# One explicit list of products over seven early PSUM banks, with the first q and k product done pass by pass

### What does this kernel compute?

```python
xn = layernorm(x)                                    # 1024 x 256
# attention: 16 heads of 16; q, k rotated, phi = elu + 1; b = clip(sigmoid(xn @ Wg + bg), 0.8, 0.9995)
S = S * b + phi_k[:, None] * v[None, :];  z = z * b + phi_k          # for each token in turn
y = (phi_q @ S) / (phi_q . z + 1e-6);     attn = y @ Wo + bo
# experts: two top-8 lists over 64 keys each, the best 8 of the 64 pairs, among 512 experts
p  = softmax(best 8 pair scores)
ew = silu(xn . down_embed[indices]) * p;  experts = sum of ew * up_embed[indices]
mlp = (silu(xn @ gate_w) * (xn @ up_w)) @ down_w                     # inner width 1024
out = x + attn + mlp + experts
```

### Which lines change?

The fixed front and the period are replaced by one written list, with tables that say after which entry each other piece of work stands. The front does three qk products as their input arrives, then all eight v products; the queries, the routing scores and the fourth qk product move into the list. The first fourteen entries use seven banks, the later ones three. The first qk product does its high by high pass before the remainders of the weights and of the input are needed. Half of the normalisation moves from ScalarE to VectorE, the high part of the qk weights from GpSimd to ScalarE, and the remainder of the v and routing weights from GpSimd to VectorE. The mask of a group becomes one VectorE instruction, and GpSimd multiplies it by one more factor. The product with the down weights gets a bank of its own, and VectorE adds it to the output by itself. The copies of the input arrive as contiguous blocks, the first weights directly after the first block, the down-embedding earlier, and into the tile of the recurrence's output.

```diff
-FRONT = 4
-START, PERIOD = 6, 6
...
+FRONT = 3
+ORDER_TEXT = """h0 k3 r0 g0 r1 g1 t0 u0 u1 t1 h1 g2 g3 h2 h3 u2 g4 u3 k4 g5 u4 k5 u5 g6 u6 g7 u7 k6 d0 d1 d2 p0 o0 p1 k7 p2 o1
+o2 g8 p3 h4 d3 u8 u9 g9 h5 h6 h7 u10 g10 o3 u11 g11 g12 g13 g14 u12 u13 u14 g15 u15 p4 d4 o4 p5 p6 d5 d6 o5 o6 p7 d7 o7"""
+KINDS = {"k": "qk", "h": "h", "g": "gate", "u": "up", "r": "queries", "t": "routing", "p": "pT", "d": "down", "o": "last"}
+ORDER = [(KINDS[w[0]], int(w[1:])) for w in ORDER_TEXT.split()]
+Z_AT = (11, 13, 22, 26, 33, 38, 45, 53)
+T_AT = (16, 20, 25, 29, 37, 42, 50, 56)
+MANY_BANKS = 14
+AT = dict(best0=5, best1=8, best_at0=10, best_at1=13, best_pairs=13, mark_pairs=15, indices=15, match_x=18, sums=20, rank_y=(18, 24, 25, 29), prob_mask=(30, 31, 32, 34, 39, 41, 46, 50), pair_sums=10, exponents=9, weigh=17, count_x=20, scale_xw=28, prob=(31, 32, 33, 37, 42, 45, 46, 52), bias=(19, 28, 39, 48), window=19, gate_decay=0, beta_T=4, scan=2, decay_T=6, dec=5, keep=2, scale0=5, scale1=5, gu2_hi=0, gu3_hi=2, gu2_lo=5, gu3_lo=4, feature3=7)
+LAG = dict(rope=0, mlp=4, feat=4)
+
+
+def early_places():
+
+    out = []
+    for t in range(FRONT):
+        out += [(("xT", 2 * t), 2 * t % 3), (("xT", 2 * t + 1), (2 * t + 1) % 3), (("qk", t), 3 + t)]
+    for g in range(2 * FRONT, NT):
+        out.append((("xT", g), g % 3))
+    for t in range(NT):
+        out.append((("v", t), (6, 7, 4, 5)[t % 4]))
+    return out
+
+
+def bank_table():
+
+    used, bank_of, was = {}, {}, {}
+    for what, b in early_places():
+        bank_of[what], was[what], used[b] = b, used.get(b), what
+    age = {b: n for n, b in enumerate((0, 1, 2, 3, 6, 7, 4, 5))}
+    for n, what in enumerate(w for w in ORDER):
+        allowed = (0, 1, 2) if n >= MANY_BANKS else (0, 1, 2, 3, 4, 5, 6)
+        b = min(allowed, key=lambda b: age[b])
+        age[b] = 100 + n
+        bank_of[what], was[what], used[b] = b, used.get(b), what
+        if n < MANY_BANKS:
+            last = dict(used)
+    return bank_of, was, last
+
+
+BANK_OF, WAS_IN, LAST_EARLY = bank_table()
+BANK7 = [what for n in range(len(ORDER)) for what in [("Z", c) for c in range(NT) if Z_AT[c] == n] + [("U", c) for c in range(NT - 1) if T_AT[c] + 2 == n]]
...
             x_in(0)
+            sp.dma_start(early[:, a:b], w_qk).then_inc(S["qk_in"], 16)
             x_in(1)
-            sp.dma_start(early[:, a:b], w_qk).then_inc(S["qk_in"], 16)
             x_in(2)
             x_in(3)
             sp.dma_start(early[:, b:N_EARLY], w_vr).then_inc(S["vr_in"], 16)
+            sp.dma_start(de_sb.rearrange("p k n -> p (k n)"), w_de).then_inc(S["de_in"], 16)
             gate_up_in(0)
             gate_up_in(1)
+            sp.dma_start(headrows, consts[:, n_rope:n_const]).then_inc(S["headrows_in"], 16)
...
                 b = q % GPH
                 pool.wait_ge(S["prob0_ready"], q + 1)
                 pool.wait_ge(S["yw_exp"], 1)
-                g.tensor_tensor(prob[:, b], prob[:, b], yw[:, q].unsqueeze(1).broadcast_to([P, NXI, NKEY]), ALU.mult).then_inc(S["prob2_ready"], 1)
+                g.tensor_tensor(prob[:, b], prob[:, b], yw[:, q].unsqueeze(1).broadcast_to([P, NXI, NKEY]), ALU.mult).then_inc(S["prob1_ready"], 1)
+                pool.wait_ge(S["prob1_ready"], q + 1)
+                pool.wait_ge(S["xw_ready"], 1)
+                g.tensor_tensor(prob[:, b], prob[:, b], xw[:, q].unsqueeze(2).broadcast_to([P, NXI, NKEY]), ALU.mult).then_inc(S["prob2_ready"], 1)
                 pool.wait_ge(S["prob2_ready"], q + 1)
                 pool.wait_ge(S["beyond1_ready"], 2)
                 g.tensor_tensor(prob[:, b, NXI - 1, NKEY - 1:NKEY], prob[:, b, NXI - 1, NKEY - 1:NKEY], beyond1[:, q:q + 1], ALU.add).then_inc(S["prob_ready"], 1)
...
+            def early_hi():
+                act.wait_ge(S["qk_in"], 16)
+                at = slice(early_at(WQK), early_at(WVG))
+                a.activation(early_p[:, HI, at], early[:, at], ACT.Copy).then_inc(S["qk_w_hi"], 1)
...
                                                             for k in range(KC)]).then_inc(S["v_done"], 1)
 
             def queries_keys(t):
-                if t < FRONT:
-                    o = bank[3 + t % 3]
-                    if t == 0:
+                wait_place_free(pe, "qk", t)
+                if t == 0:
+                    first_queries_keys()
+                    return
+                pe.wait_ge(S["xnT_lo"], 2 * (t // 2) + 2)
+                product(place("qk", t)[:], [(lambda s, k=k: xnT[:, s, k, t * P:(t + 1) * P], lambda s, k=k: early_w(WQK, s)[:, k, :])
+                               for k in range(KC)]).then_inc(S["qk_done"], 1)
+
+            def first_queries_keys():
+
+                for n, (a, b) in enumerate(((HI, HI), (LO, HI), (HI, LO))):
+                    if n == 0:
+                        pe.wait_ge(S["qk_w_hi"], 1)
+                        pe.wait_ge(S["xnT_hi"], 2)
+                    elif n == 1:
+                        pe.wait_ge(S["xnT_lo"], 2)
+                    else:
                         pe.wait_ge(S["qk_w_lo"], 1)
-                    if t % 2 == 0:
-                        pe.wait_ge(S["xnT_lo"], t + 2)
-                    if t == 2:
-                        pe.wait_ge(S["route_ready"], 2)
-                    if t == 3:
-                        pe.wait_ge(S["ropeAB_ready"], 2)
-                else:
-                    o = place("qk", t)
-                    wait_place_free(pe, "qk", t)
-                product(o[:], [(lambda s, k=k: xnT[:, s, k, t * P:(t + 1) * P], lambda s, k=k: early_w(WQK, s)[:, k, :])
-                               for k in range(KC)]).then_inc(S["qk_done"], 1)
+                    for k in range(KC):
+                        mm = t_.matmul(place("qk", 0)[:], xnT[:, a, k, 0:P], early_w(WQK, b)[:, k, :], start=n == 0 and k == 0, stop=n == 2 and k == KC - 1)
+                mm.then_inc(S["qk_done"], 1)
...
-            def down_products(g, part):
-                o = place("fin", g)[:, 0:HID]
-                if part == 0:
-                    if g % GPH == 0:
-                        prob_transposes(g)
-                    wait_place_free(pe, "fin", g)
-                    pe.wait_ge(S["mlp_ready"], (g // GPH + 1) * MC)
-                    if g == 0:
-                        pe.wait_ge(S["down_in"], 16)
-                for m in range(4 * part, 4 * part + 4):
-                    t_.matmul(o, mid[:, m, group_cols(g, HT)], down[:, m, :], start=m == 0, stop=False)
-                if part == 1 and g % GPH < GPH - 1:
-                    prob_transposes(g + 1)
+            def down_products(g):
+                wait_place_free(pe, "down", g)
+                pe.wait_ge(S["mlp_ready"], (g // GPH + 1) * MC)
+                if g == 0:
+                    pe.wait_ge(S["down_in"], 16)
+                for m in range(MC):
+                    mm = t_.matmul(place("down", g)[:, 0:HID], mid[:, m, group_cols(g, HT)], down[:, m, :], start=m == 0, stop=m == MC - 1)
+                mm.then_inc(S["d_done"], 1)
 
             def last_products(g):
-                o = place("fin", g)[:, 0:HID]
+                o = place("last", g)[:, 0:HID]
+                wait_place_free(pe, "last", g)
                 if g == 0:
                     pe.wait_ge(S["wo_in"], 16)
                     pe.wait_ge(S["ue_in"], 16)
                 pe.wait_ge(S["yT_ready"], 2 * (g // 2) + 2)
                 for k in range(HG):
-                    t_.matmul(o, yT[:, k, group_cols(g, HT)], wo[:, k, :], start=False, stop=False)
+                    t_.matmul(o, yT[:, k, group_cols(g, HT)], wo[:, k, :], start=k == 0, stop=False)
                 pe.wait_ge(S["coef_ready"], g + 1)
                 for e in range(EC):
                     mm = t_.matmul(o, coef[:, g % 2, e, :], ue[:, e, :], start=False, stop=e == EC - 1)
                 mm.then_inc(S["fin_done"], 1)
...
             pe.wait_ge(S["ident_in"], 16)
-            for g in range(4):
+            for t in range(FRONT):
+                transpose_xn(2 * t)
+                transpose_xn(2 * t + 1)
+                queries_keys(t)
+            for g in range(2 * FRONT, NT):
                 transpose_xn(g)
-            queries_keys(0)
-            transpose_xn(4)
-            transpose_xn(5)
-            queries_keys(1)
-            transpose_xn(6)
-            transpose_xn(7)
-            queries(0)
-            queries(1)
-            v_and_z(0)
-            v_and_z(1)
-            routing(0)
-            routing(1)
-            for t in range(2, NT):
+            for t in range(NT):
                 v_and_z(t)
-            queries_keys(2)
...
-                dve.wait_ge(S["xw_ready"], 1)
-                for i in range(NXI):
-                    one = v.tensor_scalar(prob[:, g % GPH, i, :], yrank[:, g, :], xcount[:, g, i:i + 1], xw[:, g, i:i + 1], ALU.is_le, ALU.mult)
-                one.then_inc(S["prob0_ready"], 1)
+                v.tensor_tensor(prob[:, g % GPH], yrank[:, g].unsqueeze(1).broadcast_to([P, NXI, NKEY]),
```

(126 more changed lines are left out.)

322 lines of the change are left out of this document (158 added, 164 removed).

### What did one profiled run look like?

The page is one execution under the profiler, slowest core; times in us unless marked ns, Lnnn a source line. Parts: engine busy times, 40 slices in busy tenths (PEclk is TensorE's granted clock), DMA queues, the critical chain, the costliest instruction groups (busy, mean ns, idle before and its releaser), DMA issues.

```text
span 206.7 us, 3165 instructions
## 1 busy us (share of the span) xinstructions
PE 181.2 (88%) x1144; PEld 146.3 (71%) x1144; DVE 136.1 (66%) x353; ACT 62.8 (30%) x135; POOL 69.7 (34%) x83
## 2 busy tenths in 40 slices
PE   0297995799779999985799999999999999999994
PEld 0155993578557777864688778878787787888993
DVE  1698679599997479999886851299788745321200
ACT  2458995373131131341022201325113133000000
POOL 7253939243630441567233224015227310000000
PEclk9999999579969999999579999999999999999999
DMA  5999300000001001001000110000000000000101
GB/s 128 329 419 411 115 6 0 0 0 0 0 0 44 10 2 56 0 0 51 3 0 0 57 48 2 36 18 0 0 3 0 0 0 3 0 0 3 51 2 51
DMA packets 3648, 9.54 MB, mean 46 GB/s; under 512 B 449, under 2 KB 721, under 8 KB 3505
## 3 DMA queue, kind: packets, MB, share of 16 engines
q1 hardware_dynamic: 3456, 8.93, 11.5%
q0 software_dynamic: 176, 0.41, 1.0%
HBM read 8.29 MB, written 1.05 MB: 45 GB/s over the span
## 4 chain that ended last, share of the span: by engine, by line
PE 64%; DVE 22%; POOL 4%; issue 4%; ACT 3%; DMA 2%; SPq 0%; DVEq 0%; POOLq 0%; ACTq 0%
PE bank L612 25%; PE bank L786 12%; PE bank L800 6%; DVE prob L1005 4%; PE bank L738 4%; PE bank L764 4%; PE bank L797 3%; DMA work<-x 2%; PE bank L707 2%; PE bank L748 2%; PE bank L721 2%; PE bank L710 2%; DVE tops L938 2%; PE bank L759 1%; DVE phi L892 1%
## 5 line engine op out<-in xcount | busy, mean ns | idle before, releaser
L786 PE MATMUL bank<-down,mid 128*128 128x256 f32 x128 | 29.4, 380 | 0.0
L612 PE MATMUL bank<-xnT,gate_p 128*128 128x512 f32 x96 | 26.8, 416 | 0.0
L786 PEld LDWEIGHTS bank<-down,mid 128*128 128x128 f32 x128 | 24.7, 196 | 2.5 <-issue 0.2
L612 PE MATMUL bank<-xnT,up_p 128*128 128x512 f32 x96 | 25.5, 401 | 0.0
L1005 DVE TENSOR_SCALAR prob<-yrank,xcount,xw 128x64 f32<-128x64 f32 x64 | 23.9, 444 | 0.0
L612 PE MATMUL bank<-early_p,xnT 128*128 128x512 f32 (+1 forms) x96 | 22.6, 389 | 0.3 <-ACT yrank L490 0.3
L1043 DVE TENSOR_TENSOR early<-bank,cst 128x512 f32<-128x512 f32 x32 | 20.4, 682 | 2.1 <-PE bank L738 2.1
L612 PEld LDWEIGHTS bank<-xnT,up_p 128*128 128x128 f32 x96 | 18.0, 188 | 3.9
L612 PEld LDWEIGHTS bank<-xnT,gate_p 128*128 128x128 f32 x96 | 17.8, 197 | 4.2 <-DVE mid L1015 0.5
L1015 DVE TENSOR_TENSOR mid<-sil,bank 128x512 f32<-128x512 f32 x16 | 10.9, 684 | 13.5 <-PE bank L612 11.0
L362 POOL TENSOR_TENSOR qz<-phi,zt 128x256 f32<-128x256 f32 x8 | 8.1, 1015 | 34.2 <-DVE zt L1023 34.2
(11 more groups left out here) (132 smaller groups left out, 303.8 us busy)
## 6 DMA issues: line engine op xcount, KB each, us to landing
work<-x SPq DMA_DIRECT2D x4, 256.0 KB, 6.8
prob<-w_gu SPq DMA_DIRECT2D x2, 512.0 KB, 10.3
mid<-w_gu SPq DMA_DIRECT2D x2, 512.0 KB, 11.4
down<-w_down SPq DMA_DIRECT2D x1, 1024.0 KB, 14.1
phi<-x SPq DMA_DIRECT2D x4, 256.0 KB, 3.1
out<-phi SPq DMA_DIRECT2D x4, 256.0 KB, 2.0
early<-w_vr SPq DMA_DIRECT2D x1, 528.0 KB, 9.6
early<-w_qk SPq DMA_DIRECT2D x1, 512.0 KB, 6.8
```

What stands on the lines that cost most here:

```text
L612: mm = t_.matmul(out_, lhs(a), rhs(b), start=i == 0, stop=i == n - 1)
L786: t_.matmul(o, mid[:, m, group_cols(g, HT)], down[:, m, :], start=m == 0, stop=False)
```

### What were the times without the change?

| | before |
|---|---|
| device time, median of 3 runs | 207.18 us (206.96 to 208.73) |
| profiled execution, its own time | 208.51 us |
| its span | 206.7 us |
| PE busy | 181.2 us (88%) |
| DVE busy | 136.1 us (66%) |
| ACT busy | 62.8 us (30%) |
| POOL busy | 69.7 us (34%) |

### What happened to the run time?

The edit saved 7.5% of the run time.

The changed kernel takes 192.43 us (191.85 to 192.85, 4 runs). The kernel before took 207.95 us in all four of its runs on that chip (207.18 us was the median of the first three), and the ratio of the two is 0.925, with a 95% interval of 0.9187 to 0.9313. The profiled execution after took 192.85 us, with a span of 191.0 us against 206.7. All ratios here leave disturbed runs out, so they can differ from the quotient of two medians.

What follows compares the result with a forecast made beforehand. TensorE was taken as the bound, busy 181.2 of 206.7 us. 207.2 minus 15.9 (idle and clock), minus 1.4 (third qk product), plus 4.5 (GpSimd) gave 194.4; predicted 194.5 us, range 188.5 to 202.

Steps and rivals of the forecast that it cites:

- the gain lies ahead of 106 us: Before about 106 us TensorE waits for small work on other engines, then runs at a lower clock; afterwards it hardly stops.
- at most 15.9 us of idle time and low clock: TensorE in 30 to 38, 38 to 45, 56 to 80 and 95 to 106 us: 9.2 us idle plus 6.7 us clock.
- the mask's eight VectorE instructions: VectorE, busy 9.78 of 11 us in 95 to 106: one instruction for eight takes most of 23.9 us away.
- the wait for the scaled queries: TensorE's wait of 3.02 us for the scaled queries should be covered by the new list.
- a third q and k product: In the front, ahead of TensorE's first long unbroken run at 19.66 us: worth another 1.4 us.
- GpSimd's second multiply: Each group's mask needs two multiplies, estimated 4 us; first four masks close together bring 4 to 5 us of TensorE waits.

### Why was the prediction right?

The prediction gave 194.5 us, 188.5 to 202, for a change from 207.18 us; the kernel took 192.43. The main cause of the gain is that from 34 to 106 us TensorE no longer waits, nor runs at a lower clock behind a wait. From 34 us on its idle time fell from 11.2 to 3.0 us, and its busy time by 7.0 us for the same 1144 matmuls: together 15.2 of the 15.7 us that the span lost. The first matmul came 2.0 us earlier, but 1.5 us of that came back as idle time before 34 us. No single edit carries the gain. Put back alone into the new kernel, the old mask costs 3.4 us, with waits of 1.73 and 1.83 us near 102 and 122 us, and three banks cost 3.8 us, with waits of 1.68 and 1.06 us in 30 to 45 us; put alone into the old kernel, the light mask gains 0.9% (0.4 to 1.4). If the two costs add, they make 7.2 of 15.5 us. The rest, about half, is left to the new order of the steps on all engines and to the edits that no run put back (the moved splits and copies, the down product's own bank); it is shown in parts only.

- That TensorE bounds the kernel, and that the gain lies ahead of 106 us: right. In 30 to 45 us TensorE is now busy all 15 us, before 11.7.
- That at most 15.9 us of idle time and low clock could be won in four stretches: about right as a sum; the idle time from 34 us on and the busy time together fell by 15.2 us. Adding the two as if independent was not. With the waits of the old kernel filled with products that nothing reads, the clock stayed at 1.00, and the kernel gained only 1.1% (0.56 to 1.66), 2.3 us. At 38 to 45 us the lost clock had been free, since the chain of the decay on the other engines decided when the work behind it could start. The clock's 7.0 us are worth that much only when the waits go with it.
- That the mask's eight VectorE instructions were what held TensorE near 95 us: wrong. With the light mask alone in the old kernel the wait was still 3.28 us (3.52 before). VectorE then stood idle at the last step of a q and k product (its feature), which waited for ScalarE and GpSimd, with the score masks behind it in order. With that feature two entries later as well the wait was gone, and one of 2.50 us appeared at 105 us. The mask matters once the order is right: there the old mask costs 3.4 us.
- That the wait for the scaled queries, ahead of the first chunk's transposes, would be covered: right. It was 3.02 us at 58.34; the new kernel comes to the first transposes at 52.56 us without waiting. In the old kernel with the light mask and the later feature, moving the routing's comparisons behind the query weights on VectorE took that wait from 3.24 us to none in the traced execution, so it was a matter of what stood ahead on VectorE. The Trainium skill, in "TensorE: Matmul & The Clock Gate", section on the architectural detail, calls ScalarE and VectorE strict first in, first out; the traces agree: with the light mask alone in the old kernel VectorE sat idle for 1.80 us before a feature at 93.88 us while the scores, whose masks came later in its order, had been made by 91.6 us.
- That a third q and k product ahead of the long run of v products is worth 1.4 us: wrong. At 33.7 us the new kernel had done an expert product and a gate product (1.4 us each) which the old one had not, but lacked a queries product (1.4 us) and the routing (1.95 us): 0.6 us behind. The front gained nothing by then; the lead, 5.8 us and more work done, was built between 34 and 58 us.
- That GpSimd's second multiply gives back 4.5 us: wrong. It was sized from a 128x256 multiply of 1.0 us, doubled; the two took 1.28 and 1.04 us, not 2 and 2, and in the new kernel TensorE never waited on an experts' mask. The first of the two stood in the trace of the kernel before, at 1.28 us, and would have sized them. The idea was not empty: with the light mask in the old order the second multiply lay, with 1.04 us, in the chain that held TensorE near 95 us.

That 194.5 came so close to 192.4 is in part luck, since wrong terms cancelled. Without the 4.5 us of GpSimd the sum is 4.5 us lower; without the 1.4 us of the third product it is 1.4 higher; the 15.9 us that came out as 15.2 make it 0.7 higher; and the front gave 0.5 us (2.0 less 1.5) that was not in it. That is 2.9 us below 194.4, and the kernel before, whose fourth run took its median from 207.18 to 207.95 us, adds 0.8: 192.3 us.

What stays open: how the remaining half divides among the moved steps and the other edits. Starting the v products first, ahead of the queries and the routing, made the old kernel with the light mask slower by 3.5 us; ScalarE then held an activation of the expert products for which TensorE waited 5.6 us. So that part of the new front helps, if it does, only together with the later places of ScalarE's work. Doing the first q and k product pass by pass is no part of the gain: in one piece the new kernel took 191.39 us.

### What carries over to other kernels?

When every engine takes its work in order, look at the busy engine's idle time for the step it stands at, then at what stands behind that step: a step that waits for a third engine belongs several entries after it, behind what the bounding engine needs next. A single such move can merely shift the wait to the next place, here 3.3 us near 95 us into 2.5 us at 105 us, so the list has to be set as a whole, with banks enough for the products that fill the waits. A lower clock behind a wait is no separate gain where another engine's chain decides the next start.

### What did the runs show of the hardware that was not expected?

Forty products that nothing reads made a kernel faster, by 1.1% (0.56 to 1.66), by keeping the granted clock at 1.00. Before, 98 to 106 us ran at 0.57; the filled kernel has 1.00 throughout.

Waits of about equal length were not followed by the same clock. TensorE's stretches behind a wait: first in the kernel before (wait of 3.52 us near 95 us); then with the light mask alone, behind its wait of 3.24 us near 57 us and behind its wait of 3.28 us in the same place as that of 3.52:

```profile
98.00:106.00 8.00, 6.57 (x46) 0.57 0.01 2
```

```profile
57.00:62.00 5.00, 4.38 (x15) 0.70 0.00 0
98.00:106.00 8.00, 7.87 (x66) 1.00 0.01 2
```

A clock of 0.57 or 0.70 over a stretch is a mixture of the two levels, 1.2 and 2.4 GHz. The Trainium skill, "TensorE: Matmul & The Clock Gate", section "What's actually happening", has the clock gated to the lower level when the array has been idle and says that the judging runs free of the kernel; the first agrees with the drops above, and the second would fit that equal waits differ, but no run here shows it by itself.

The first matmuls were as slow as those behind a fall of the clock, though the profile's granted clock reads 1.00 there. TensorE of the new kernel:

```profile
7.74 2.90 PE L700 MATMUL bank<-early_p,xnT 128*128 128x512 f32 x6 [0.58 <-ACT xnT L504]
```

Six matmuls of this shape take 1.5 to 1.75 us later in the same trace, and 2.91 us behind the wait after which the clock fell in the kernel with three banks. So in the first 16 us a reading of 1.00 goes with matmuls at about half their later speed, in both kernels (2.90 us at 11.59 us before); why it reads so stays open.

Short VectorE instructions in the front differ between traces of the same front. The same small product (L900 in the new kernel, L897 in the one that has the old mask put back, which differs only further on), VectorE in order of time:

```profile
11.02 0.86 DVE L900 SCALAR_TENSOR_TENSOR shift<-mv,rstd 128x2 f32<-128x2 f32 x1
```

```profile
10.95 0.16 DVE L897 SCALAR_TENSOR_TENSOR shift<-mv,rstd 128x2 f32<-128x2 f32 x1
```

The long run of v products then starts at 20.23 us in the one and at 19.44 in the other, which is why a difference of 1 us at the start is not settled by a few runs.
